# Second attention's weights split in its own opening steps; its query weights added up by POOL during the first feed-forward, which normalises in place

## The chip, the cores and the metric

One core of one Trainium2 chip. The metric is the device time of one execution in microseconds (us); lower is better. Before: 2827.17 us, the median of 3 runs (2822.68 to 2831.16).

## The reference

Two layers on x of 4 x 512 x 512 (fp32). Each layer is an attention and a feed-forward, each followed by `x = layernorm(x + ...)`. The part around the change:

```python
x = _layernorm(x + _L0_attn_ref(x, ...))
x = _layernorm(x + _L0_ffn_ref(x, lut, gate_idx, up_idx, down_idx))   # INTER = 1376
x = _layernorm(x + _L1_attn_ref(x, W_Q, W_K, W_V, W_O))
x = _layernorm(x + _L1_ffn_ref(x, w_gate_up, w_proj))

def _L1_attn_ref(x, W_Q, W_K, W_V, W_O):          # 32 query heads, 8 key/value heads, d_head 64
    q = einsum('bpd,hdk->bphk', x, W_Q); k = einsum(..., W_K); v = einsum(..., W_V)
    gq = q.reshape(b, s, n_kv, g, d_head).transpose(0, 1, 3, 2, 4)
    scores = einsum('bqgnh,bknh->bnqk', gq, k) / sqrt(64)     # sums over the group g
    pattern = softmax(where(causal, -1e5, scores))
    return einsum('bqnh,nhd->bqd', einsum('bknh,bnqk->bqnh', v, pattern), W_O)
```

The scores sum over the 4 query heads of a group, so the four blocks of W_Q can be added up once, and only 8 summed heads are projected.

## The kernel before

Everything runs on one core. `x` (128 x 16 x 512 fp32) stays in SBUF for the whole program. A matmul at fp32 precision is made of three in fp32r (`mm3`): each operand is split into a rounded high part (a copy on ACT) and a rest (a subtraction on DVE or POOL).

The program is a row of blocks, each with its own instruction list for each engine; engines meet at a block's end. In order: `load_and_transpose`, `first_attention`, `first_ffn`, `load_second`, `second_attention`, `last_ffn`.

**`first_ffn`** goes over 4 batches of 512 tokens, and in each over 11 tiles (`IT`) of the inner width. For a tile PE projects gate and up (L1132, L1135), ACT applies silu (L1187), DVE multiplies (L1247), ACT takes the high part (L1189), DVE the rest (L1249), and PE adds the tile's part of the output into PSUM (L1115). Beside it, 24 pieces in each batch of the last feed-forward's weights are quantised: ACT casts (L1197, L1198), PE sums (L1123), DVE takes six steps (L1225 to L1238), SP stores (L1078) and loads the next piece (L1088). PE waits at L1123 for ACT's cast. During batch 0 ACT and POOL also split this stage's own weights (L1177 and L1161, 1536 columns each). The layer norm of the next batch is spread over tiles 3 to 7 (`norm_between`); it writes `xn`, PE transposes `xn` (L987), and POOL copies `xn` back into `x` (`norm_keep`, L971), for which DVE waits (`n.kept`) before it adds the output to `x` (L1261). Batch 0 and batch 3 are written out; SP, POOL, PE, ACT and DVE go over the batches between in hardware loops (`Fori`).

**`load_second`**, a block of its own, loads seven 1 MB arrays (L1290): four blocks of W_Q, then W_K, W_V, W_O. DVE adds the four blocks (L1309, 3 additions of 128 x 2048), ACT copies the high parts of the four weights (L1300), DVE subtracts (L1312). SP also clears the semaphores of an earlier stage there (`clear_old`).

**`second_attention`** then opens with constants on DVE (L1766 to L1770), the layer norm of batch 0 (`norm_vector`: L925, L929, L932; the square root is ACT's, L976; L940, L943), 16 transposes on PE (L1579), ACT's and DVE's split of the transposed x (L1642, L1714), and the projections of q, k and v for the first pair of heads (L1458). ACT evacuates them (L1634, L1638, L1628), POOL takes the rests (L1596), SP copies halves of the results (`stack`, L1428) into the score operands, and the pipeline of heads starts: scores (L1510), mask (L1730), maximum, exponentials (L1658), transposes, values. Project-out (`project_out`) first happens in batch 1's steps.

Of the kernel before, what the change touches and what calls it, by code (L numbers as in the profile page):

```python
# [14 lines left out]
P = 128  # L15
# [6 lines left out]
GQ = 4  # L22
# [994 lines left out]
def first_ffn(s, whi, wlo):  # L1017
    nc = s.nc
    w32 = s.w32_d.rearrange("p c n -> p (c n)")
    with ExitStack() as ctx:  # L1020
        sb = lambda name, shape, dt=F32: ctx.enter_context(nc.sbuf_tensor(name, shape, dt))
        sem = lambda name: s.semaphore(name)
        n = Norm(nc, ctx, "d", semaphore=sem)
        xn = sb("d_xn", [P, QT, D])
# [30 lines left out]
        q_out = [sem(f"d_q_out{i}") for i in range(2)]  # L1055
        block = ctx.enter_context(nc.Block())

# [7 lines left out]
        def _(sp):  # L1065
# [13 lines left out]

            def batch(b, before):  # L1080
                for q in range(PPB):
# [19 lines left out]
        def _(pe):  # L1101
            def batch(b, after):
# [24 lines left out]
                for it in range(IT):  # L1127
# [10 lines left out]
                    if after and it == IT - 1:  # L1138

                        pe.wait_ge(silu_done, IT * b + IT)  # L1140
                        transpose_tensor(s, n, xn, b + 1, pe, (0, 1))
                    if it >= 1:
                        finish(it - 1)
                if after:
                    transpose_tensor(s, n, xn, b + 1, pe, (2, 3))
# [4 lines left out]
            transpose_tensor(s, n, xn, 0, pe)  # L1150
            batch(0, True)
            with pe.Fori(1, B - 1) as b:
# [4 lines left out]
        def _(pool):  # L1157
# [8 lines left out]
            norm_keep(s, n, xn, 0, pool)  # L1166
            for it in range(2, IT):
                weight_rest(it)
            with pool.Fori(1, B) as b:
                norm_keep(s, n, xn, b, pool)  # L1170

        @block.scalar
        def _(act):
# [33 lines left out]
            with act.Fori(1, B - 1) as b:  # L1207
# [4 lines left out]
        def _(dve):  # L1212
# [3 lines left out]
            def batch(b, after):  # L1216
# [24 lines left out]
                for it in range(IT):  # L1241
# [9 lines left out]
                    if after:  # L1251
                        norm_between(s, n, xn, b + 1, dve, it - NORM_IT)
# [4 lines left out]
                dve.wait_ge(n.kept, QT * b + QT)  # L1257
# [5 lines left out]
            norm_vector(s, n, lambda t: s.x[:, t, :], xn, 0, dve)  # L1263
            transpose_vector(s, n, xT, 0, dve)
            with dve.Fori(0, B - 1) as b:
# [6 lines left out]


def load_second(s, w):
    nc = s.nc
    with ExitStack() as ctx:
        cols = KT * D
        raw = ctx.enter_context(nc.sbuf_tensor("e_raw", [P, 7, cols], F32))
        raw_in = [ctx.enter_context(nc.semaphore(f"e_raw_in{i}")) for i in range(7)]
        summed = ctx.enter_context(nc.semaphore("e_summed"))  # L1280
        hi_done = ctx.enter_context(nc.semaphore("e_hi_done"))
        lo_done = ctx.enter_context(nc.semaphore("e_lo_done"))
        block = ctx.enter_context(nc.Block())
        slot = [0, 4, 5, 6]

        @block.sync
        def _(sp):
            blocks = [s.w_q_d[g] for g in range(GQ)] + [s.w_k_d, s.w_v_d, s.w_o_d]
# [842 lines left out]
```

## Time and profile before

| | |
|---|---|
| runs, median (lowest, highest) | 2827.17 us (2822.68, 2831.16) |
| profiled execution, own time | 2822.36 us |
| its span, first to last instruction | 2820.6 us |
| time around the span | 1.76 us |
| busy: PE, DVE, ACT, POOL | 88%, 72%, 55%, 44% |
| mean granted TensorE clock | 0.966 |
| first feed-forward | about 1494 to 1960 us of the span |
| `load_second` | 1960.3 to 1986.0 us |
| second attention | 1986.0 to 2418.4 us |

Times in the rows are microseconds from the start of the span unless marked ns. An engine's idle time before an instruction stands in brackets with what ended it.

### The profile page before, as it was taken

To read this page: it belongs to the slowest core of one execution; us is meant where nothing else is said; L and a number is where in the kernel's file an instruction comes from. 1 tells how busy PE (TensorE), PEld (TensorE's weight loads), DVE (VectorE), ACT (ScalarE), POOL (GpSimd) and SP (SyncE) were. 2 spreads that over 40 slices of the span, in tenths; PEclk is the share of its full clock that TensorE was granted. 3 is DMA by queue.
4 is the path that set the end of the run, shared out by engine and by line. 5 is a ranking of instruction groups with operands and counts; after the bars stand their busy time and mean duration, and the time that the engine had idled before them with its cause. 6 is when DMAs were issued, how large, how long until landed. Compare 5 with 4: busy or idle time off the path is not lost. (4 is left out here: it accounts for less than half of the span.)

```text
span 2820.6 us, 38376 instructions
## 1 busy us (share of the span) xinstructions
PE 2494.2 (88%) x12364; PEld 1931.1 (68%) x12364; DVE 2018.4 (72%) x3277; ACT 1561.8 (55%) x3725; POOL 1237.0 (44%) x1100
## 2 busy tenths in 40 slices
PE   4899998999989999999985899996599999799997
PEld 3677776777767767677664666774477877588886
DVE  2788888888888888888884777766477767344544
ACT  2676777776777677676763332321476666342331
POOL 2766766666666566766663300000011211245443
PEclk9999999999999999999998999998699999899999
DMA  3212222122221221222212211112223322110000
GB/s 108 60 50 57 61 53 60 50 57 61 53 61 50 57 61 46 68 50 57 60 46 98 83 45 45 47 42 107 75 68 69 74 60 46 51 40 16 15 0 30
DMA packets 106868, 157.71 MB, mean 56 GB/s; under 512 B 14784, under 2 KB 52160, under 8 KB 105792
## 3 DMA queue, kind: packets, MB, share of 16 engines
q1 hardware_dynamic: 106688, 155.47, 20.5%
q8 instruction: 93, 1.52, 0.2%
q14 instruction: 87, 0.71, 0.1%
HBM read 59.86 MB, written 19.01 MB: 28 GB/s over the span
## 5 line engine op out<-in xcount | busy, mean ns | idle before, releaser
L827 DVE TENSOR_TENSOR b_pT_lo<-T,b_pT_hi 128x512 fp32r<-128x512 f32 x512 | 328.7, 682 | 85.3 <-ACT b_pT_hi L704 83.3
L780 DVE TENSOR_REDUCE b_mx<-S 128x2 f32<-128x1024 f32 x256 | 311.8, 1218 | 78.2 <-PE S L436 78.1
L673 ACT ACTIVATE b_probs<-S,b_nm 128x512 f32<-128x512 f32 x512 | 351.2, 700 | 0.0
L450 PE MATMUL T<-ident,b_probs 128*128 128x128 f32 x2048 | 273.2, 277 | 18.0 <-ACT b_probs L673 17.8
L704 ACT CAST b_pT_hi<-T 128x512 fp32r<-128x512 f32 x512 | 274.6, 587 | 21.3 <-PE T L450 15.8
L450 PEld LDWEIGHTS T<-ident,b_probs 128*128 128x128 f32 x2048 | 242.6, 143 | 63.8 <-ACT b_probs L673 32.5
L467 PE MATMUL O<-b_pT_hi,b_v 128*128 128x512 f32 x512 | 221.5, 433 | 27.2 <-DVE b_pT_lo L827 27.1
L502 POOL TENSOR_TENSOR b_rope_x<-b_rope_x,b_cos 128x512 f32<-128x512 f32 (+1 forms) x98 | 161.8, 1651 | 170.1 <-DVE b_rope_s L808 169.9
L1596 POOL TENSOR_TENSOR e_lo<-e_m,e_hi 128x512 fp32r<-128x512 f32 x32 | 41.2, 1286 | 385.4 <-ACT e_hi L1638 385.4
L467 PE MATMUL O<-b_pT_lo,b_v 128*128 128x512 f32 x512 | 205.6, 402 | 0.0
L436 PE MATMUL S<-b_kl,b_qs 128*128 128x512 f32 x512 | 182.4, 437 | 0.0
L328 PE MATMUL M<-xT_hi,b_wq_hi 128*128 128x512 f32 x392 | 165.5, 422 | 15.0 <-POOL b_wq_lo L553 11.8
L429 PE MATMUL S<-b_kh,b_qs 128*128 128x512 f32 x512 | 163.9, 401 | 9.4 <-DMA b_qs<-b_rope_l 9.4
L531 POOL TENSOR_TENSOR b_o_lo<-b_o,b_o_hi 128x512 fp32r<-128x512 f32 x64 | 82.7, 1292 | 197.2 <-ACT b_o_hi L682 197.2
L510 POOL TENSOR_TENSOR b_rope_l<-b_rope_x,b_rope_h 128x512 fp32r<-128x512 f32 (+1 forms) x98 | 129.3, 1319 | 80.5 <-ACT b_rope_h L633 80.5
L656 ACT ACTIVATE b_over<-b_mx,b_nsink_g 128x2 f32<-128x2 f32 x256 | 75.7, 296 | 159.8 <-DVE b_mx L780 159.1
L328 PE MATMUL M<-xT_hi,b_wq_lo 128*128 128x512 f32 x392 | 158.5, 404 | 0.0
L328 PE MATMUL M<-xT_lo,b_wq_hi 128*128 128x512 f32 x392 | 156.8, 400 | 0.0
L467 PEld LDWEIGHTS O<-b_pT_hi,b_v 128*128 128x128 f32 x512 | 98.5, 192 | 81.9 <-DVE b_o L793 36.0
L1986 DVE TENSOR_TENSOR f_h<-f_silu,O 128x512 f32<-128x512 f32 x64 | 44.0, 687 | 152.3 <-PE O L1873 135.5
L1926 POOL TENSOR_TENSOR f_square<-f_h 128x512 f32<-128x512 f32 x60 | 62.5, 1041 | 161.3 <-DVE f_h L1986 161.3
L506 POOL TENSOR_TENSOR b_rope_x<-b_rope_x,b_rope_s 128x512 f32<-128x512 f32 (+1 forms) x98 | 125.5, 1281 | 14.8 <-POOL b_rope_s L503 0.4
(254 smaller groups left out, 7205.2 us busy)
## 6 DMA issues: line engine op xcount, KB each, us to landing
b_qs<-b_rope_h SPq DMA_DIRECT2D x130, 128.0 KB, 2.3
b_qs<-b_rope_l SPq DMA_DIRECT2D x130, 128.0 KB, 2.3
d_q_raw<-in_w_ternary SPq DMA_DIRECT2D x96, 128.0 KB, 2.1
b_idx<-in_idx SPq DMA_DIRECT2D x33, 260.0 KB, 2.7
b_kh<-b_rope_h SPq DMA_DIRECT2D x66, 128.0 KB, 2.3
b_kl<-b_rope_l SPq DMA_DIRECT2D x66, 128.0 KB, 2.3
w<-b_wsel SPq DMA_DIRECT2D x32, 260.0 KB, 2.0
e_kh<-e_hi SPq DMA_DIRECT2D x64, 128.0 KB, 2.4
```

The source lines that it names most:

```text
L328: ins = nc.tensor.matmul(s.M[:], *products[i], start=i == 0, stop=i == len(products) - 1)
L429: nc.tensor.matmul(s.S[:, bank, :], qs[:, h, P * t:P * (t + 1)], kh[:, b % 2, :], start=True, stop=False)
L436: last = nc.tensor.matmul(s.S[:, bank, :], qs[:, h, P * t:P * (t + 1)], kl[:, b % 2, :], start=False, stop=True)
L450: last = nc.tensor.transpose(s.T[:, i, P * t:P * (t + 1)], probs[:, head % 2, t, P * kt:P * (kt + 1)], s.ident[:])
L467: last = nc.tensor.matmul(s.O[:], v[:, par, 2 * c + i, :], pT[part][:, i, :], start=c + i + part == 0, stop=c + i + part == 3)
L502: nc.gpsimd.tensor_tensor(rope_x[rows, :], rope_x[rows, :], cos[rows, :], ALU.mult).then_inc(rope_cos, 1)
L506: nc.gpsimd.tensor_tensor(rope_x[rows, :], rope_x[rows, :], rope_s[rows, :], ALU.add).then_inc(rope_r, 1)
L510: nc.gpsimd.tensor_tensor(rope_l[rows, :], rope_x[rows, :], rope_h[rows, :].bitcast(F32), ALU.subtract).then_inc(rope_lo, 1)
L673: last = nc.scalar.activation(probs[:, h % 2, t, :], s.S[:, 2 * ((st - 1) % 2) + i, :], ACT.Exp, bias=nm[:, h % 2, t:t + 1], scale=SCALE, ...
L704: nc.scalar.copy(pT[0][:, i, :], s.T[:, i, :]).then_inc(t_hi, 1)
L780: nc.vector.reduce_max(mx[:, st % 2, :], s.S[:, 2 * (st % 2):2 * (st % 2) + 2, :], AX.X).then_inc(mx_done, 1)
L827: nc.vector.tensor_tensor(pT[1][:, i, :], s.T[:, i, :], pT[0][:, i, :].bitcast(F32), ALU.subtract).then_inc(t_lo, 1)
```

## The change

In `first_ffn` the norm writes into the rows of `x` themselves: `xn`, POOL's copies and DVE's wait for them go. The loops over batches are written out. SP loads the first block of W_Q (1 MB, tile `wq_sum`) after batch 0, and in batches 1 and 2 loads 24 pieces of 128 x 256 of the other three blocks; POOL adds each to `wq_sum`.

The block `load_second` goes. In `second_attention` ACT first copies the high part of the query weights, POOL subtracts, and W_K, W_V, W_O come through `probs` and are split by ACT and DVE between the opening steps. DVE's norm comes ahead of the constants. `vT`, `m32` and `o32` now lie in `wq_sum`. The semaphores of `first_ffn` are cleared in `second_attention` and those of `second_attention` in `last_ffn`, both by SP.

```diff
-def first_ffn(s, whi, wlo):
+WQ_PIECES = 8
+WQ_COLS = KT * D // WQ_PIECES
+def first_ffn(s, whi, wlo, wq_sum):
...
-        n = Norm(nc, ctx, "d", semaphore=sem)
-        xn = sb("d_xn", [P, QT, D])
+        n = Norm(nc, ctx, "d", keeps=False, semaphore=sem)
+        wq_part = sb("d_wq_part", [P, WQ_COLS])
...
+            def load_wq(i):
+                g, part = divmod(i, WQ_PIECES)
+                cols = slice(WQ_COLS * part, WQ_COLS * (part + 1))
+                if i > 0:
+                    sp.wait_ge(wq_added, i)
+                sp.dma_start(wq_part[:], s.w_q_d[g + 1].rearrange("p k n -> p (k n)")[:, cols]).then_inc(wq_part_in, 16)
...
                     if q >= 3 or before:
                         store(b, q - 3)
+                    if b in (1, 2) and q % 2 == 1 and (b - 1) * 12 + q // 2 < WQ_PIECES * (GQ - 1):
+                        load_wq((b - 1) * 12 + q // 2)
             batch(0, False)
-            with sp.Fori(1, B) as b:
+            sp.dma_start(wq_sum[:], s.w_q_d[0].rearrange("p k n -> p (k n)")).then_inc(wq_in, 16)
+            for b in range(1, B):
                 batch(b, True)
...
-            with pe.Fori(1, B - 1) as b:
+            for b in range(1, B - 1):
                 batch(b, True)
...
-            norm_keep(s, n, xn, 0, pool)
             for it in range(2, IT):
                 weight_rest(it)
-            with pool.Fori(1, B) as b:
-                norm_keep(s, n, xn, b, pool)
+            pool.wait_ge(wq_in, 16)
+            for i in range(WQ_PIECES * (GQ - 1)):
+                cols = slice(WQ_COLS * (i % WQ_PIECES), WQ_COLS * (i % WQ_PIECES + 1))
+                pool.wait_ge(wq_part_in, 16 * (i + 1))
+                if i >= WQ_PIECES:
+                    pool.wait_ge(wq_added, i)
+                nc.gpsimd.tensor_tensor(wq_sum[:, cols], wq_sum[:, cols], wq_part[:], ALU.add).then_inc(wq_added, 1)
...
-                dve.wait_ge(n.kept, QT * b + QT)
...
-def load_second(s, w):
...
-def second_attention(s, w):
+def second_attention(s, w, pool_of_rows):
...
# SP
+            sp.dma_start(probs[:, 0], s.w_k_d).then_inc(w_in[0], 16)
+            sp.dma_start(probs[:, 1], s.w_v_d).then_inc(w_in[1], 16)
             sp.dma_start(spread[...], s.causal_d).then_inc(causal_in, 16)
+            sp.wait_ge(w_lo[1], 1)
+            sp.dma_start(probs[:, 0], s.w_o_d).then_inc(w_in[2], 16)
+            s.clear_old(sp)
...
# PE
             for name, bank in (("q", s.M[:]), ("k", s.O[:]), ("v", s.S[:, 3, :])):
                 freed.clear()
+                pe.wait_ge(w_lo["qkv".index(name)], 1)
                 project(name, 0, 0, 12, bank)
...
# POOL
+            pool.wait_ge(w_hi, 1)
+            nc.gpsimd.tensor_tensor(w[1][:, 0].rearrange("p k n -> p (k n)"), wq_sum[:],
+                                    w[0][:, 0].rearrange("p k n -> p (k n)").bitcast(F32), ALU.subtract).then_inc(w_lo[0], 1)
             qk_rest(0)
...
# ACT
+                if c == 0 and head < 2:
+                    act.wait_ge(w_lo[2 if head else 3], 1)
...
+            def weight_split(i):
+                act.wait_ge(w_in[i - 1], 16)
+                nc.scalar.copy(w[0][:, i], probs[:, (i - 1) % 2]).then_inc(w_hi, 1)
+            nc.scalar.copy(w[0][:, 0].rearrange("p k n -> p (k n)"), wq_sum[:]).then_inc(w_hi, 1)
             norm_scalar(s, n_, 0, act)
             for kt in range(KT):
                 turned_high(0, kt, s.T[:, kt % 2, :])
+            weight_split(1)
+            weight_split(2)
             for name, bank in (("q", s.M[:]), ("k", s.O[:]), ("v", s.S[:, 3, :])):
                 evacuate(name, 0, bank)
+            weight_split(3)
...
# DVE
+            def weight_rest(i):
+                dve.wait_ge(w_hi, i + 1)
+                nc.vector.tensor_tensor(w[1][:, i], probs[:, (i - 1) % 2], w[0][:, i].bitcast(F32),
+                                        ALU.subtract).then_inc(w_lo[i], 1)
+            norm_vector(s, n_, lambda t: s.x[:, t, :], s.x[:, 0:QT, :], 0, dve)
             nc.vector.memset(ignore[:], IGNORE).then_inc(consts, 1)
...
-            norm_vector(s, n_, lambda t: s.x[:, t, :], s.x[:, 0:QT, :], 0, dve)
             for kt in range(KT):
                 turned_low(0, kt, s.T[:, kt % 2, :])
+            weight_rest(1)
+            weight_rest(2)
             v_split(0)
+            weight_rest(3)
...
# last_ffn, SP
             for it in range(HT):
+                if it == 2:
+                    s.clear_old(sp)
```

ACT's and DVE's loops over batches in `first_ffn` are written out in the same way as PE's.

## Rows read from the trace of the kernel before

**Rows 1.** The page, busy time of each engine.

```profile
PE 2494.2 (88%) x12364; PEld 1931.1 (68%) x12364; DVE 2018.4 (72%) x3277; ACT 1561.8 (55%) x3725; POOL 1237.0 (44%) x1100
```

**Rows 2.** By tile, `e_raw`: ns min/median/max, first and last start (us).

```profile
L1290 SPq DMA_DIRECT2D e_raw<-in_w_q x4: 349/422/654, 1960.3 to 1961.6; - x4
L1300 ACT CAST w_hi<-e_raw x4: 1892/1893/1897, 1974.9 to 1980.3; 128x2048 fp32r<-128x2048 f32 x4
L1312 DVE TENSOR_TENSOR w_lo<-e_raw,w_hi x4: 2282/2283/2291, 1976.9 to 1983.5; 128x2048 fp32r<-128x2048 f32 x4
L1309 DVE TENSOR_TENSOR e_raw<-e_raw x3: 2291/2292/2293, 1967.7 to 1972.6; 128x2048 f32<-128x2048 f32 x3
...
DMA to landing us min/median/max: 4.7/10.9/16.7
```

**Rows 3.** Timeline, 1957 to 2024: start, duration, engine, line, instruction, idle before.

```profile
1957.56 2.47 DVE L1261 TENSOR_TENSOR x<-x,S 128x512 f32<-128x512 f32 x4
...
1987.94 2.47 DVE L925 BATCH_NORM_STATS2 en_stats<-x 128x6 f32<-128x512 f32 x4
...
1990.77 0.17 DVE L932 TENSOR_SCALAR en_var<-en_mv 128x4 f32<-128x4 f32 x1
...
1991.42 1.91 DVE L943 TENSOR_SCALAR x<-x,en_mv,en_rstd 128x512 f32<-128x512 f32 x4
1993.48 1.94 PE L1579 MATMUL T<-ident,x 128*128 128x128 f32 x8 [39.02 <-DVE x L943]
...
1997.97 0.59 ACT L1642 CAST e_xT_hi<-T 128x512 fp32r<-128x512 f32 x1 [0.27 <-PE T L1579]
...
2004.86 0.59 ACT L1634 COPY e_m<-M 128x512 f32<-128x512 f32 x1 [6.30 <-PE M L1458]
...
2007.50 0.51 SPq L1428 DMA_DIRECT2D e_qs<-e_hi  x1
...
2012.31 0.58 ACT L1628 COPY e_vT<-S 128x512 f32<-128x512 f32 x1
...
2021.88 0.43 DVE L1730 COPY_PREDICATED S<-e_causal,e_ignore 128x256 f32<-128x256 uint16 x1 [6.76 <-PE S L1514]
```

**Rows 4.** Timeline, 1563 to 1575: a norm step of batch 0 beside POOL.

```profile
1567.30 3.49 POOL L1161 TENSOR_TENSOR ffn_lo<-ffn_lo,ffn_hi 128x1536 fp32r<-128x1536 f32 x1 [6.80 <-ACT ffn_hi L1177]
...
1568.14 2.67 DVE L932 TENSOR_SCALAR dn_var<-dn_mv 128x4 f32<-128x4 f32 x1
```

**Rows 5.** Timeline, 1495 to 1512: the first feed-forward's opening.

```profile
1500.99 6.79 POOL L1161 TENSOR_TENSOR ffn_lo<-ffn_lo,ffn_hi 128x1536 fp32r<-128x1536 f32 x2 [15.07 <-ACT ffn_hi L1177]
...
1504.52 5.51 DVE L943 TENSOR_SCALAR d_xn<-x,dn_mv,dn_rstd 128x512 f32<-128x512 f32 x4
1508.24 2.82 POOL L971 COPY x<-d_xn 128x512 f32<-128x512 f32 x4 [0.45 <-DVE d_xn L943]
```

**Rows 6.** Who waited for whom on SP's queue, 1490 to 1510: us, times, longest.

```profile
SPq L1085 <- ACT ffn_hi L1177: 1.3, 1, 1.3
```

**Rows 7.** Windows, first to last silu of batches 0, 2 and 3.

```profile
core 0: us, PE busy (x) PEld busy (x) DVE busy (x) ACT busy (x) POOL busy (x), PEclk, DMA share, GB/s
1518.89:1625.47 106.58, 89.44 (x370) 66.97 (x369) 78.28 (x154) 40.11 (x74) 33.69 (x13) 0.95 0.26 79
...
1749.59:1836.54 86.95, 84.18 (x370) 63.93 (x369) 63.66 (x158) 27.97 (x66) 2.96 (x4) 1.00 0.16 45
1853.35:1942.24 88.89, 85.55 (x370) 65.03 (x369) 59.48 (x145) 25.19 (x63) 0.00 (x0) 0.98 0.17 47
```

**Rows 8.** The page's costliest groups: busy us, mean ns, idle before.

```profile
L1596 POOL TENSOR_TENSOR e_lo<-e_m,e_hi 128x512 fp32r<-128x512 f32 x32 | 41.2, 1286 | 385.4 <-ACT e_hi L1638 385.4
```

**Rows 9.** Timeline, 1757 to 1770: one tile of batch 2.

```profile
1760.59 0.69 DVE L1247 TENSOR_TENSOR d_h<-d_silu,O 128x512 f32<-128x512 f32 x1 [0.54 <-PE O L84]
...
1762.14 0.41 ACT L1198 ACTIVATE d_q_abs<-d_q_raw 128x256 bf16<-128x256 f32 x1
...
1763.12 0.28 PE L1123 MATMUL M<-d_q_abs,d_blocks 128*128 128x256 bf16 x1
```

More of the change, by code:

```diff
@@ L1206, in _ @@
             batch(0, True)
-            with act.Fori(1, B - 1) as b:
+            for b in range(1, B - 1):
                 batch(b, True)
@@ L1361, in second_attention @@
         sb = lambda name, shape, dt=F32: ctx.enter_context(nc.sbuf_tensor(name, shape, dt))
-        sem = lambda name: ctx.enter_context(nc.semaphore(name))
-        n_ = Norm(nc, ctx, "e", keeps=False)
+        sem = lambda name: s.semaphore(name)
+        n_ = Norm(nc, ctx, "e", keeps=False, semaphore=sem)
         xT = [sb(f"e_xT_{m}", [P, KT, L], F32R) for m in ("hi", "lo")]
-        m32 = sb("e_m32", [P, L])
+        wq_sum = pool_of_rows
+        vT, m32 = wq_sum[:, 0:L], wq_sum[:, L:2 * L]
+        o32 = wq_sum[:, 2 * L:4 * L].rearrange("p (two n) -> p two n", two=2)
         hi = sb("e_hi", [P, L], F32R)
@@ L1385, in second_attention @@
         causal_in = sem("e_causal_in")
+        w_in = [sem(f"e_w_in_{x}") for x in "kvo"]
+        w_hi = sem("e_w_hi")
+        w_lo = [sem(f"e_w_lo_{x}") for x in "qkvo"]
         consts = sem("e_consts")
@@ L1627, in evacuate @@
                         act.wait_ge(v_m, g)
-                    nc.scalar.copy(vT[:], bank).then_inc(vT_in, 1)
+                    nc.scalar.copy(vT, bank).then_inc(vT_in, 1)
                     return
@@ L1633, in evacuate @@
                     act.wait_ge(qk_lo, r)
-                nc.scalar.copy(m32[:], bank).then_inc(m_in, 1)
+                nc.scalar.copy(m32, bank).then_inc(m_in, 1)
                 act.wait_ge(m_in, r + 1)
@@ L1637, in evacuate @@
                     act.wait_ge(stacked, 192 * (r // 2) + 64 * (r % 2))
-                nc.scalar.copy(hi[:], m32[:]).then_inc(qk_hi, 1)
+                nc.scalar.copy(hi[:], m32).then_inc(qk_hi, 1)
             def turned_high(b, kt, bank):
@@ L2047, in build @@
             first_attention(s, xT_hi, xT_lo)
-        with ExitStack() as c:
-            whi, wlo = (c.enter_context(nc.sbuf_tensor(f"ffn_{n}", [P, LUT_COLS], F32R)) for n in ("hi", "lo"))
-            s.begin()
-            first_ffn(s, whi, wlo)
-            s.drop_old()
-        with ExitStack() as c:
-            w = [c.enter_context(nc.sbuf_tensor(f"w2_{n}", [P, 4, KT, D], F32R)) for n in ("hi", "lo")]
-            load_second(s, w)
-            s.drop_old()
-            second_attention(s, w)
+        with ExitStack() as kept:
+            wq_sum = kept.enter_context(nc.sbuf_tensor("wq_sum", [P, KT * D], F32))
+            with ExitStack() as c:
+                whi, wlo = (c.enter_context(nc.sbuf_tensor(f"ffn_{n}", [P, LUT_COLS], F32R)) for n in ("hi", "lo"))
+                s.begin()
+                first_ffn(s, whi, wlo, wq_sum)
+                s.drop_old()
+            with ExitStack() as c:
+                w = [c.enter_context(nc.sbuf_tensor(f"w2_{n}", [P, 4, KT, D], F32R)) for n in ("hi", "lo")]
+                s.begin()
+                second_attention(s, w, wq_sum)
+                s.drop_old()
         with ExitStack() as c:
```

63 lines of the change are left out of this document (16 added, 47 removed).

## The prediction

> **What bounds the kernel now.** I read the page first. PE is busy for 88% of the span and no other engine for more than 72% [rows 1], so time can come only from stretches in which PE stands, or from PE's clock. The largest such stretch is in the timeline where the first feed-forward ends and the second attention begins [rows 3]. PE stood for 39.02 us ahead of its first transpose at 1993.48, and DVE's last addition of the feed-forward ended at 1957.56 + 2.47 = 1960.03. `load_second` lies between. The view by tile shows what it does [rows 2]: loads from 1960.3 on, which land after 4.7 to 16.7 us; DVE's three additions from 1967.7 to 1972.6 + 2.3; four copies on ACT from 1974.9; four subtractions on DVE, the last ending at 1983.5 + 2.3 = 1985.8. Then the second attention opens. From the first load at 1960.30 to PE's first transpose it is 33.18 us. That stretch is what the change shortens. The feed-forward itself is bound by PE: a tile takes 86.95 / 10 = 8.7 us in batch 2, with PE busy for 84.18 of 86.95 us [rows 7].
>
> **The change, part by part.** All times below count from the start of the new block, which I call zero and set at 1960.3 as before.
>
> *What goes.* The whole of `load_second`, 25.7 us from 1960.3 to the 1986.0 at which the next block begins. Its loads, 3 x 2.29 us of additions, 4 x 1.89 of copies and 4 x 2.28 of subtractions [rows 2] must reappear elsewhere.
>
> *The new chain to PE's first transpose.* DVE goes straight into the norm. Before, it took from 1987.94 to 1990.77 + 0.17 = 1990.94 for statistics and variance, 3.0 us [rows 3], so the variance would be ready at 3.1 or so. But ACT copies 2048 columns from the start (1.89 us [rows 2]), and POOL then subtracts 2048 columns, beginning at about 1.96. The trace has no POOL subtraction of 2048 columns. The nearest rows are 3.49 us and 6.79 / 2 = 3.40 us for 1536 columns [rows 4, 5] and 1.29 us for 512 [rows 8]. I take 3.49 x 2048 / 1536 = 4.65 us, so POOL ends at 6.6. The variance step of DVE does not run beside such a POOL instruction: four columns took 2.67 us in batch 0, from 1568.14 to 1570.81, and POOL's subtraction ended at 1570.79 [rows 4]. So I let the variance end at 6.6. From its end to PE's first transpose it was 1993.48 - 1990.94 = 2.54 us [rows 3]: square root, reciprocal, four normalisations. PE starts at 9.2. The gain is 33.2 - 9.2 = **24.0 us**.
>
> Bounds: if POOL didn't hold DVE at all, PE would start at 3.1 + 2.5 = 5.6, a gain of 27.6. If POOL took twice as long, PE would start at 13.8, a gain of 19.4. I take the middle one because the same instruction pair is in [rows 4].
>
> *W_K, W_V, W_O.* They are loaded at zero and land by about 8 us even at twice the shortest landing of 4.7 [rows 2]; nobody reads them before 14. To see the cover I stay on the clock of before, where the rest of the opening keeps its place behind PE's first transpose (that is, 24.0 later than it will be). ACT's last copy of the transposed x ends at 1998.56, and its next task, evacuating q, begins at 2004.86 after 6.30 idle [rows 3]. Two copies of 1.89 us end at 2002.4: 2.5 us to spare. DVE's subtractions then run from 2000.5 to 2002.8 and 2005.1. The projection of k begins at about 2004.6, when that of q ends, so W_K's rest has 1.8 us to spare, and v comes 12 matmuls later. W_O is loaded behind W_K's rest, at 2002.8, and lands by about 2008; ACT is free after 2012.31 + 0.58 = 2012.9 and copies until 2014.8. DVE is free from 2021.88 - 6.76 = 2015.1, subtracts until 2017.4, and the next thing waited for on it is the mask at 2021.88: 4.5 us to spare [rows 3]. The exponentials' wait for that rest comes behind the mask. So: nothing. With all this cover gone it would be 3 x 1.89 + 3 x 2.28 = 12.5 us.
>
> *SP's queue.* Between W_O's load and the first copy of the queries, due at 2007.50 [rows 3], SP now clears 39 semaphores. At the first feed-forward's opening it cleared 54 and issued four loads between 1494 and 1499.7 (it then still waited 1.3 us for the copy that POOL's 1500.99 followed [rows 5, 6]), at most 0.1 us each. 39 take at most 3.9, from 2003.3 to 2007.2. Covered, narrowly; uncovered by one or two tenths at worst. The 49 cleared in `last_ffn` follow its first two loads, while ACT widens those. I put them at nothing, at most 4.9 us if the third tile of weights waited for them.
>
> *The first feed-forward's opening.* DVE's four normalisations took 5.51 us there [rows 5], against 1.91 for four undisturbed ones [rows 3]. The first stands behind POOL's subtractions until 1507.78, as before; POOL's copies back to `x` from 1508.24 on go [rows 5]. After 1507.78 three normalisations at 0.48 remain, ending at 1509.3 to 1509.5 in place of 1510.03. Gain **0.5 us**, between 0 and 0.7. In the other batches neither POOL's copies nor DVE's wait for them is ever what PE waits for: nothing.
>
> *The loops written out.* Batch 3 was straight code already and took 88.89 us against 86.95 for batch 2 in a loop [rows 7]; its PE clock was 0.98, not 1.00, and one wait of PE made the rest. I take nothing for steady tiles. It could be 2 x 1.9 = 3.9 us if those 1.9 belonged to straight code.
>
> *24 loads and additions in batches 1 and 2.* A POOL addition of 256 columns has no row either. From 1.29 us for 512 and 3.49 for 1536 [rows 4, 8], 2.15 ns a column, it is 0.74 us, 24 of them 17.8 us, on an engine that is nearly free (2.96 of 86.95 us [rows 7]). What they can cost is DVE's time: while POOL works, DVE's steps with the quantised pieces stand. In a tile of batch 2 DVE waits 0.54 us for PE ahead of its multiplication, and ACT's first cast ends at 1762.55, 0.57 ahead of PE's sum at 1763.12 [rows 9]. Together 1.1 us of slack in each tile against one addition of 0.74, hardly more than one to a tile (24 in 22 tiles). So nothing on PE. The loads (128 KB each) and the 1 MB behind batch 0 stand ahead of SP's piece loads, which run three pieces ahead, over 8 us: nothing.
>
> **The sum:** 24.0 + 0.5 = 24.5 us. The profiled execution took 2822.36 us, so it becomes 2797.9. It lay 4.8 us under the median of the runs shown, and the median becomes 2827.2 - 24.5 = **2802.7 us**.
>
> **Rivals.**
>
> *POOL's additions reach PE.* Batch 0 speaks for it: it took 106.58 us, 19.6 more than batch 2, with 33.69 us of POOL work, nearly all weight subtractions [rows 7]. At that rate, 19.6 / 33.7 = 0.58 us of PE time for each us of POOL, 17.8 us cost 10.3 and the median comes to 2813. If each addition went through in full it would be 17.8 and 2820.5, which is still faster than before. Against it: POOL's pieces there are 3.4 us long, over the 1.1 us of slack, ACT does 1.5 us copies besides, and these are 0.74. The Trainium skill speaks against the move too: "Perfetto Trace Analysis", Optimizing Scalar/DVE Operations, says that GpSimd and DVE share a port, so that moving operations between the two might not help. By that rule the sum would be this rival's; by the slack of the rows it is mine.
>
> *The splits in the opening are not covered.* The cover of W_K's rest is only 1.8 us, and a POOL instruction beside DVE's subtraction could eat it. In full it costs 12.5 us: 2815.
>
> *Straight code is what made batch 0 slow.* Then batches 1 and 2 each take on its 19.6 us, 39 in all, and the median comes to 2842, slower than before. It decides from 12.3 us a batch on. Batch 3, straight as well, at 88.89 us speaks strongly against it [rows 7].
>
> **How the numbers follow.** My forecast 0.83, the additions 0.08, the splits 0.05, straight code 0.03, something else 0.01. The forecast's own range is the opening's 19.4 to 27.6 us, the feed-forward's 0 to 0.7, and 3.9 lost to straight code: from 2827.2 - 28.3 = 2798.9 to 2827.2 - 15.5 = 2811.7. The runs before lay 4.5 us under and 4.0 over their median, which I allow below, where the middle of my bounds is likelier than their ends: 2796 to 2811. Half of the second and third rivals lies inside. Within 0.3% (8.5 us), about what a measurement of this kernel can tell from no change, comes only the additions in full: 0.02. Slower: 0.03. Faster: 0.95.
>
> **What the changed profile would show.** PE's idle ahead of its first transpose in the second attention falls from 39.0 to 15 us. DVE's variance step there is long and ends with POOL's subtraction of 2048 columns, 4.5 to 4.8 us. The projection of k begins right behind that of q, and the mask keeps its distance of 28.4 us from the first transpose (2021.88 - 1993.48). First to last silu stays at 87 us in batches 1 and 2. The prediction is wrong if that grows by a microsecond a batch or more, if POOL's subtraction is over 6 us, or if PE waits for DVE ahead of k or for SP's copies ahead of the first scores.

## The result, and the profile after

The changed kernel took 2793.55 us (median of 4 runs, 2784.50 to 2799.34), the kernel before on the same chip 2824.93 (4 runs, 2817.33 to 2831.16): ratio 0.9893, 95% interval 0.9869 to 0.9917. It is faster, as forecast. The time lies 2.5 us under the range's low end of 2796.0, 9.2 under the forecast. Of these 9.2 us, 2.2 come from the kernel before, whose median moved from 2827.17 to 2824.93 with a fourth run; the gain is 31.4 us where I forecast 24.5. As a ratio the forecast was 1 - 24.5 / 2824.9 = 0.9913, inside the interval. The profiled execution, the fastest of the four, took 2784.50 us; its span is 2782.7.

I began with the page, busy time by engine. PE's instructions are as many as before [rows 1] and POOL has gained.

```profile
PE 2483.1 (89%) x12364; PEld 1923.9 (69%) x12364; DVE 2008.8 (72%) x3273; ACT 1559.0 (56%) x3725; POOL 1248.5 (45%) x1109
```

Then the timeline of the changed kernel: the first feed-forward's normalisations (first row, against [rows 5]), then the new opening (against [rows 2, 3]).

```profile
1491.08 4.87 DVE L943 TENSOR_SCALAR x<-x,dn_mv,dn_rstd 128x512 f32<-128x512 f32 x4
...
1943.95 2.47 DVE L1285 TENSOR_TENSOR x<-x,S 128x512 f32<-128x512 f32 x4
1946.71 1.90 ACT L1680 CAST w_hi<-wq_sum 128x2048 fp32r<-128x2048 f32 x1 [6.34 <-PEq L1024]
...
1948.69 4.50 POOL L1604 TENSOR_TENSOR w_lo<-wq_sum,w_hi 128x2048 fp32r<-128x2048 f32 x1 [118.97 <-ACT w_hi L1680]
1949.94 3.27 DVE L932 TENSOR_SCALAR en_var<-en_mv 128x4 f32<-128x4 f32 x1
1953.70 1.92 DVE L943 TENSOR_SCALAR x<-x,en_mv,en_rstd 128x512 f32<-128x512 f32 x4
1955.67 1.97 PE L1571 MATMUL T<-ident,x 128*128 128x128 f32 x8 [14.78 <-DVE x L943]
...
1961.65 0.76 PE L1447 MATMUL M<-e_xT_hi,w_hi 128*128 128x512 f32 x1 [1.49 <-DVE e_xT_lo L1720]
1962.61 4.49 DVE L1774 TENSOR_TENSOR w_lo<-e_probs,w_hi 128x2048 fp32r<-128x2048 f32 x2 [1.11 <-ACT w_hi L1678]
...
1968.64 0.47 SPq L1412 DMA_DIRECT2D e_qs<-e_hi  x1
...
1983.19 0.43 DVE L1736 COPY_PREDICATED S<-e_causal,e_ignore 128x256 f32<-128x256 uint16 x1 [4.80 <-PE S L1507]
```

This is the predicted chain. POOL subtracts for 4.50 us and ends at 1953.19; DVE's variance step, four columns, begins at 1949.94 and ends with it, at 1953.21; PE starts at 1955.67. From DVE's last addition (1946.42) that is 9.25 us; before it was 1993.48 - 1960.03 = 33.45 [rows 3]. The Trainium skill ("SBUF — State Buffer", Who interferes with whom) says that GpSimd and some forms of DVE's scalar operations and casts use one port pair, each for the whole of its instruction. The trace agrees: a step that takes 0.17 us alone took 3.27 here.

Where did 2820.6 - 2782.7 = 37.9 us go? Each trace is split at the same instructions: DVE's last addition of the first attention (L803), of the first feed-forward, PE's first transpose, and the last addition of the second attention.

| stage | before | after | difference |
|---|---|---|---|
| up to the first attention's end, code not changed | 1494.05 | 1481.18 | -12.87 |
| first feed-forward | 465.98 | 465.24 | -0.74 |
| opening, to PE's first transpose | 33.45 | 9.25 | -24.20 |
| rest of the second attention | 424.62 | 424.24 | -0.38 |
| last feed-forward | 402.50 | 402.79 | +0.29 |

A third of the difference stands in a stage that the diff does not touch. The windows below show that stage and the batches of the first feed-forward (against [rows 7]); first the changed kernel, then the one before. Columns as in [rows 7].

```profile
0.00:1481.18 1481.18, 1324.10 (x7004) 1007.55 (x7004) 1210.98 (x1792) 1013.57 (x2608) 940.97 (x869) 0.99 0.22 58
...
1504.96:1609.26 104.30, 87.93 (x370) 65.97 (x369) 77.58 (x154) 40.11 (x75) 31.13 (x9) 0.97 0.25 81
1627.54:1716.67 89.13, 85.61 (x370) 65.03 (x369) 64.02 (x157) 27.97 (x66) 8.10 (x11) 0.98 0.20 59
1735.83:1823.35 87.52, 84.08 (x370) 63.99 (x370) 62.50 (x155) 27.97 (x65) 7.50 (x11) 1.00 0.21 59
1841.55:1928.63 87.08, 84.13 (x370) 64.03 (x370) 57.99 (x143) 25.20 (x62) 0.00 (x0) 1.00 0.16 46
```

```profile
0.00:1494.05 1494.05, 1334.58 (x7004) 1015.50 (x7004) 1214.33 (x1792) 1015.66 (x2608) 940.67 (x869) 0.98 0.22 58
```

The same 7004 matmuls kept PE busy 10.5 us longer before, at a lower mean clock. And the batch that takes 89.13 us has a clock of 0.98, as batch 3 had at 88.89 before. So there are three questions. Is the 12.87 the change's doing, or does it come and go with the clock? What do the additions cost? Which of the covered work is really covered?

### The profile page after: what moved, and what is told of

The parts are those of the page before. It is cut to its first block and busy times, and to the rows that moved or that the text cites. A ratio compares the mean times of both kernels' runs of the same rounds, so it can differ in the third digit from the quotient of the medians.

```text
span 2782.7 us, 37513 instructions
## 1 busy us (share of the span) xinstructions
PE 2483.1 (89%) x12364; PEld 1923.9 (69%) x12364; DVE 2008.8 (72%) x3273; ACT 1559.0 (56%) x3725; POOL 1248.5 (45%) x1109
## 5 line engine op out<-in xcount | busy, mean ns | idle before, releaser
L1589 POOL TENSOR_TENSOR e_lo<-wq_sum,e_hi 128x512 fp32r<-128x512 f32 x32 | 41.5, 1295 | 211.5 <-ACT e_hi L1634 211.5
```

## The experiments

Ratios are to the kernel before on the same chip, with 95% intervals.

| run | ratio | this, us | before, us | span of its profile |
|---|---|---|---|---|
| e1_after_again | 0.9916 (0.9891 to 0.9941) | 2804.38 | 2826.84 | 2801.5 |
| e2_before_again | 0.9999 (0.9985 to 1.0014) | 2827.15 | 2826.84 | 2817.4 |
| e3_no_additions | 0.9910 (0.9888 to 0.9931) | 2802.43 | 2826.84 | 2803.4 |
| e4_pool_after_norm | 0.9891 (0.9871 to 0.9911) | 2795.32 | 2826.84 | 2793.9 |
| e5_feed_forward_alone | 0.9991 (0.9980 to 1.0003) | 2819.88 | 2820.88 | 2823.2 |
| e6_additions_four_times | 0.9915 (0.9888 to 0.9941) | 2798.76 | 2820.88 | 2802.7 |
| e7_splits_uncovered | 0.9917 (0.9895 to 0.9938) | 2797.82 | 2820.88 | 2798.3 |
| e8_root_first | 0.9836 (0.9813 to 0.9858) | 2776.21 | 2820.88 | 2778.7 |
| e9_subtraction_in_halves | 0.9858 (0.9837 to 0.9878) | 2781.89 | 2821.21 | 2780.7 |
| e10_after_third | 0.9908 (0.9886 to 0.9930) | 2797.18 | 2821.21 | 2794.3 |
| e11_mask_cast_later | 0.9846 (0.9820 to 0.9873) | 2776.07 | 2820.62 | 2770.4 |

**e1, e2, e10: both kernels again.** The changed kernel twice, the one before once, no line edited.

> The changed kernel once more. Theory A (the opening is the gain, the rest is spread of stages that the change leaves alone): the opening, from DVE's last addition of the first feed-forward to PE's first transpose of the second attention, is again 9.2 to 9.4 us (33.45 before), and the first attention's stage, which took 12.9 us less in the first trace of the changed kernel, comes out anywhere between the 1481 and 1494 us of the two traces so far. The ratio over five rounds is about 0.9913 (2825 - 24.5). Theory B (the change makes the first attention faster too): that stage ends at 1481 us again and the ratio is about 0.987.

> The kernel before, against itself: what the measurement and the traces spread with nothing changed. Theory A: the first attention's stage is not tied to 1494 us, it comes out as low as in the changed kernel as likely as not; single times spread over 10 us or more. Theory B: the stage stays at 1494 us within 2 us. Ratio 1.000 in both.

> The changed kernel a third time. Theory A (gain 24 us, the first 31.4 us was spread of the untouched stages): ratio 0.9905 to 0.992, the first attention's stage between 1481 and 1502 us and the longer the more 10 us windows of it have a granted clock under 0.95 (about 1.9 us each), the opening 9.2 us. Theory B (the change also shortens untouched stages): ratio 0.987 to 0.989, that stage under 1486 us.

Measured: the medians of the changed kernel lie 22.5 us (e1) and 24.0 us (e10) under the kernel before, where the first measurement gave 31.4. The opening is 9.24 us in both, the first attention's stage 1495.10 and 1491.16, not 1481.18. The kernel before, traced again in e2, took 1486.63 in that stage, 7.4 less than in its first trace, with the same code. What follows: the 24.2 us of the opening come back every time, the 12.87 do not, and theory B fails in all three runs.

Thirteen traces were taken that share the first attention's code. Its stage took 1481.18 (after), 1482.07 (e11), 1486.63 (e2), 1490.10 (e8), 1490.26 (e6), 1490.82 (e4), 1491.16 (e10), 1491.69 (e7), 1492.00 (e9), 1494.05 (before), 1495.10 (e1), 1495.43 (e5) and 1502.45 (e3). The spread is 21 us, nearly the size of the effect under study. Of the stage's windows of 10 us from 144 us on, those with a granted clock under 0.95 number 2, 3, 8, 8, 8, 10, 9, 10, 9, 11, 13, 12 and 13, in the same order. A straight line through them gives 1.56 us for each, with a correlation of 0.94. (Counted from 24 us on, the correlation is 0.82; before 144 us PE is busy for only two thirds of the time.)

The traces' records of the granted clock say it more closely. From 144 us to the stage's end the mean clock was 0.9962 in the changed kernel, 0.9874 in the one before and 0.9812 in e3. Length times what is missing to 1 is 5.1, 17.1 and 25.6 us of full-speed time lost. Over the thirteen traces each microsecond lost so goes with 1.0 us of the stage's length, with a correlation of 0.97. So a lower granted clock accounts for 12.0 of the 12.87 us. It does not follow the kernel: the changed one lost 5.1, 15.4 (e10) and 20.5 us (e1), the one before 17.1 and 13.7 (e2).

Windows of e3, and of the changed kernel, at one place:

```profile
0.00:1502.45 1502.45, 1341.37 (x7004) 1019.84 (x7004) 1216.21 (x1792) 1016.14 (x2608) 941.65 (x869) 0.98 0.22 57
...
474.00:484.00 10.00, 7.58 (x37) 5.78 (x36) 7.62 (x11) 5.88 (x15) 8.19 (x8) 0.83 0.42 118
```

```profile
474.00:484.00 10.00, 9.78 (x54) 7.98 (x54) 7.53 (x11) 7.39 (x20) 7.40 (x8) 1.00 0.27 67
```

In e3 the timeline shows PE idle for 2.42 us just there, behind DVE's rest of v:

```profile
478.04 1.11 PE L341 MATMUL M<-ident,b_spread 128*128 128x128 f32 x4 [2.42 <-DVE b_v L815]
```

The changed kernel has the same wait at the same step, with no fall of the clock behind it:

```profile
474.22 0.65 PE L341 MATMUL M<-ident,b_spread 128*128 128x128 f32 x4 [2.40 <-DVE b_v L815]
```

The four transposes took 1.11 us in one, at the lower level of 1.2 GHz, and 0.65 in the other, at 2.4. All thirteen traces have this wait of 2.4 to 3.0 us here, and the clock fell behind it in six (before, e3, e5, e7, e9, e10) and stayed at 1.00 in seven. A clock that falls, or doesn't, behind one recurring wait is what the traces show. No run removes that wait, so its part in the spread is not shown.

**e3: no additions.** It leaves out the additions and their loads, so that the second attention's queries are projected with the first block of W_Q alone.

```diff
-                    if b in (1, 2) and q % 2 == 1 and (b - 1) * 12 + q // 2 < WQ_PIECES * (GQ - 1):
-                        load_wq((b - 1) * 12 + q // 2)
...
-            for i in range(WQ_PIECES * (GQ - 1)):
...
-                nc.gpsimd.tensor_tensor(wq_sum[:, cols], wq_sum[:, cols], wq_part[:], ALU.add).then_inc(wq_added, 1)
```

> Leaves out the 24 loads and additions of the other three blocks of the query weights, so it projects with the first block alone. Theory A (slack covers them): the first to last silu of batches 1 and 2 stays within 1 us of the changed kernel's 89.1 and 87.5 us, the time equal to the changed kernel's within 2 us. Rival (they reach PE at 0.58 us for each us of POOL work): 10 us faster than the changed kernel, batches 1 and 2 each 5 us shorter.

Windows, first to last silu of batches 1 and 2, without additions:

```profile
1651.60:1738.89 87.29, 84.34 (x370) 64.13 (x370) 62.72 (x157) 27.98 (x66) 0.00 (x0) 1.00 0.16 46
...
1758.06:1845.06 87.00, 84.05 (x370) 63.89 (x369) 61.55 (x155) 27.99 (x65) 0.00 (x0) 1.00 0.15 44
```

Ratio 0.9910 against 0.9916: no gain that can be measured. Batch 2 is 0.5 us shorter than the changed kernel's 87.52, both at a clock of 1.00. Batch 1 ran at 0.98 in the changed kernel and at 1.00 here; its partner at 0.98 is e5 below, also without additions, with 88.54 us against 89.13. What follows: at one clock the additions cost 0.5 to 0.6 us a batch, about 1.1 us in all. My theory holds, the rival of 5 us a batch does not.

**e6: each addition four times.** The query weights then hold four times the last three blocks.

```diff
-                    sp.wait_ge(wq_added, i)
+                    sp.wait_ge(wq_added, 4 * i)
...
-                if i >= WQ_PIECES:
-                    pool.wait_ge(wq_added, i)
-                nc.gpsimd.tensor_tensor(wq_sum[:, cols], wq_sum[:, cols], wq_part[:], ALU.add).then_inc(wq_added, 1)
+                for j in range(4):
+                    if i + j > 0:
+                        pool.wait_ge(wq_added, 4 * i + j)
+                    nc.gpsimd.tensor_tensor(wq_sum[:, cols], wq_sum[:, cols], wq_part[:], ALU.add).then_inc(wq_added, 1)
```

> The changed kernel with each of the 24 additions made four times (so the sum is not the reference's): 3.0 us of POOL in a tile in place of 0.74. Theory (a tile has 1.1 us of slack on DVE and ACT before PE waits): what lies over the slack reaches PE, up to 1.9 us in each of 22 tiles, batches 1 and 2 together 20 to 42 us longer, if the additions fall in DVE's steps with two operands in SBUF; less where they fall beside its waits. Rival (PE is not sensitive to POOL's work at all, and batch 0 is slow by ACT's copies and straight code): less than 5 us.

```profile
1639.32:1729.62 90.30, 84.73 (x370) 64.16 (x370) 71.15 (x156) 27.96 (x66) 33.68 (x43) 1.00 0.20 59
...
1749.08:1839.08 90.00, 84.48 (x370) 63.96 (x370) 69.73 (x154) 27.97 (x66) 32.80 (x42) 1.00 0.20 58
```

These are the windows of batches 1 and 2. POOL now works 33.68 us in a batch, as in batch 0 before [rows 7], and still the batch is only some 3 us longer than without additions, at the same clock of 1.00, where batch 0 was 19.6 longer than batch 2. DVE's busy time rose from 62.72 to 71.15 us: it is held, and little of it reaches PE. The two batches together are 6.0 us longer than in e3 for 66.5 us of POOL, 0.09 us for each microsecond. The whole feed-forward took 472.84 us against 466.89 in e1, 5.9 us for 72 more additions of 0.74 us, 53 us of POOL: 0.11 (and some 1.5 us more if e6's batch 1 had not run at 1.00, where e1's ran at 0.98). The rate of 0.58 that my rival took from batch 0 fails, and so did my theory's own expectation that four in a row must break through a slack of 1.1 us a tile. Either the cover is larger than the two waits that I added up, or a few additions rarely meet a due step; no run here tells these apart.

**e5: the first feed-forward's part alone** (in place, straight code, no additions), with `load_second` kept.

```diff
 # in the changed kernel: load_second back, no wq_sum, no splits in the opening
-def first_ffn(s, whi, wlo, wq_sum):
+def first_ffn(s, whi, wlo):
...
+            load_second(s, w)
```

> The kernel before with only the first feed-forward's share of the change: the norm in place, no copies back, the loops over batches written out. No query weights are loaded there, and the block that loads and splits the second attention's weights stays. Theory: 0.5 us in the feed-forward's opening (DVE's four normalisations 4.9 us in place of 5.51), nothing else; ratio 0.9998, the opening of the second attention 33.5 us as before, the whole feed-forward 465 to 470 us. Rival (straight code costs what batch 0 costs over batch 2): the feed-forward 20 to 39 us longer, ratio 1.007 or more.

Windows of e5, first to last silu of batches 0, 1 and 3:

```profile
1520.90:1625.14 104.24, 87.90 (x370) 65.88 (x369) 77.57 (x154) 40.10 (x75) 31.11 (x9) 0.97 0.26 81
1643.42:1731.96 88.54, 85.59 (x370) 64.99 (x369) 62.42 (x157) 27.98 (x65) 0.00 (x0) 0.98 0.15 45
...
1857.59:1944.61 87.02, 84.07 (x370) 63.89 (x369) 57.03 (x141) 25.20 (x62) 0.00 (x0) 1.00 0.15 44
```

And batches 0 and 1 of e2, the kernel before:

```profile
1513.89:1619.85 105.96, 88.57 (x370) 66.41 (x370) 78.43 (x154) 40.11 (x75) 33.73 (x13) 0.97 0.26 79
1638.28:1726.79 88.51, 85.72 (x370) 65.07 (x369) 62.90 (x157) 27.97 (x66) 2.95 (x4) 0.98 0.16 45
```

The ratio 0.9991 can't be told from no change. Looped or straight, a batch of steady tiles takes 87.0 us at a clock of 1.00 and 88.5 at 0.98: straight code costs nothing, and of the 1.9 us of batch 3 that I kept as a bound about 1.5 were clock. Batch 0 is 1.7 us shorter at one clock of 0.97. What went there are POOL's four copies and DVE's wait for them (33.73 to 31.11 us of POOL), and DVE's loop, which began at batch 0 in the kernel before; no run takes these apart.

One part of the expectation failed: the opening of the second attention took 35.53 us, not 33.5. The first two blocks of W_Q landed later behind their issue. In e5, then in the kernel before:

```profile
1971.46 4.71 DVE L1307 TENSOR_TENSOR e_raw<-e_raw 128x2048 f32<-128x2048 f32 x2 [9.05 <-DMA e_raw<-in_w_q]
```

```profile
1967.70 4.70 DVE L1309 TENSOR_TENSOR e_raw<-e_raw 128x2048 f32<-128x2048 f32 x2 [7.67 <-DMA e_raw<-in_w_q]
```

DVE waited 1.4 us longer for them, and 0.7 us longer for the mask's load. Why loads landed later there stays open.

**e7: the cover of the splits taken away.** ACT copies the high parts of W_K and W_V ahead of three of its four copies of the transposed x.

```diff
-            for kt in range(KT):
-                turned_high(0, kt, s.T[:, kt % 2, :])
+            turned_high(0, 0, s.T[:, 0, :])
             weight_split(1)
             weight_split(2)
+            for kt in range(1, KT):
+                turned_high(0, kt, s.T[:, kt % 2, :])
```

> The changed kernel with ACT's copies of W_K and W_V put behind the first of the four transposed tiles, not behind the last. Theory (in the changed kernel these copies are free only because ACT has nothing to do behind the last tile): the two copies of 1.86 us stand on the chain of transposes, the first projection begins 9 to 9.8 us after PE's first transpose in place of 5.98, the rest of the opening follows, total 3 to 4 us more than the changed kernel. Rival (ACT isn't on that chain): no change.

ACT's timeline in e7:

```profile
1969.46 3.70 ACT L1678 CAST w_hi<-e_probs 128x2048 fp32r<-128x2048 f32 x2
1973.06 1.07 ACT L1638 CAST e_xT_hi<-T 128x512 fp32r<-128x512 f32 x2
```

The first projection's matmul came 9.21 us after PE's first transpose instead of 5.98, the mask 30.84 instead of 27.5 to 28.7. The ratio can't show 3.2 us; the trace does: the copies, moved, delay everything behind them. What follows: in the changed kernel those 3.71 us of copies really are hidden, where the prediction had them.

**e4: POOL's subtraction behind the norm**, to see whether it is what holds the variance.

```diff
             pool.wait_ge(w_hi, 1)
+            pool.wait_ge(n_.xn_done, QT)
```

> The changed kernel with POOL's subtraction of the query weights made to wait until DVE has normalised batch 0. Theory (the subtraction holds DVE's variance step, 3.27 us in place of 0.17): the variance step is back at 0.17 to 0.2 us, PE's first transpose comes 2.9 to 3.1 us sooner after the feed-forward's last addition (6.2 to 6.4 us in place of 9.25), and q's projection isn't held up, since POOL ends at about 10.7 us and q begins at 12.2. Total 3 us less than the changed kernel. Rival (DVE's variance step is long for another reason): it stays at 3.3 us, nothing gained; or q's projection waits for POOL instead and the gain is given back.

Timeline of e4:

```profile
1961.23 0.17 DVE L932 TENSOR_SCALAR en_var<-en_mv 128x4 f32<-128x4 f32 x1
...
1963.86 1.97 PE L1571 MATMUL T<-ident,x 128*128 128x128 f32 x8 [11.68 <-DVE x L943]
1963.95 4.51 POOL L1605 TENSOR_TENSOR w_lo<-wq_sum,w_hi 128x2048 fp32r<-128x2048 f32 x1 [122.94 <-DVE x L943]
...
1966.56 1.99 DVE L1783 CAST e_causal<-e_spread 128x128 uint16<-128x128 int32 x1 [1.74 <-DMA e_spread<-in_causal]
...
1972.66 0.76 PE L1447 MATMUL M<-e_xT_hi,w_hi 128*128 128x512 f32 x1 [1.49 <-DVE e_xT_lo L1721]
```

The variance step takes 0.17 us again and PE starts 6.16 us after the feed-forward's last addition, 3.1 earlier: it was POOL that held it. But the projection comes 8.80 us behind the first transpose: 14.96 us in all against 15.22. The gain is given back. DVE first waits 1.74 us for the mask's load, which stands behind two loads of 1 MB and lands 7.7 us after its issue (1.7 in the kernel before, where nothing stands ahead of it); then its cast, 0.23 us elsewhere, takes 1.99 beside POOL, and the transposed x waits behind it. The timed ratio, 0.9891, can't be told from e1's.

**e8: the square root first, everywhere.** e4's edit, and in both feed-forwards' openings ACT's square root ahead of its weight copies. In the first, ACT's copies of the transposed x also go ahead of its second weight copy.

```diff
+            norm_scalar(s, n, 0, act)
             weight_split(0)
-            weight_split(1)
-            norm_scalar(s, n, 0, act)
             transpose_scalar(s, n, xT, 0, act)
+            weight_split(1)
             batch(0, True)
...
+            norm_scalar(s, n, 0, act)
             widen(0)
             widen(1)
-            norm_scalar(s, n, 0, act)
```

> The kernel in which POOL's subtraction waits for the norm, and in both feed-forwards ACT's square root of the opening norm put ahead of its copies of weights. Theory (the norm's last steps wait in both openings for a square root that stands behind weight copies, and in the first then for POOL's port): the first feed-forward's PE starts 8 to 9.6 us sooner, the last one's 4 to 5 us; 12 to 14.5 us in all over the kernel with the waiting subtraction, ratio to the kernel before about 0.986 to 0.985. Rival (the weights' landing and splitting are the true limit of both openings): 3 us or less, since the first projections then wait for POOL's or ACT's weights.

Timeline of e8, first feed-forward:

```profile
1493.76 0.20 ACT L976 ACTIVATE dn_dev<-dn_var 128x4 f32<-128x4 f32 x1
1494.21 1.92 DVE L943 TENSOR_SCALAR x<-x,dn_mv,dn_rstd 128x512 f32<-128x512 f32 x4
...
1496.28 1.94 PE L987 MATMUL T<-ident,x 128*128 128x128 f32 x8 [6.90 <-DVE x L943]
```

The root comes 3.7 us after the stage before instead of 9.7, and so the four normalisations are done before POOL's first subtraction starts at 1496.83: they fell from 4.87 to 1.92 us. PE starts 6.18 us after the stage before instead of 15.1; in the last feed-forward 6.84 instead of 12.1. The stages are 456.46 and 398.50 us against 466.9 and 402.9 in e10. The ratio is 0.9836.

**e9 and e11: e8 with the opening's remaining waits.** In e9 the query weights' copy and subtraction go in two halves, the second behind the norm. In e11 the mask's cast goes behind DVE's second weight rest.

```diff
# e9, POOL; ACT's copy likewise
+            for half in range(2):
+                cols = slice(KT // 2 * D * half, KT // 2 * D * (half + 1))
+                pool.wait_ge(w_hi, half + 1)
+                if half == 1:
+                    pool.wait_ge(n_.xn_done, QT)
# e11, DVE
-            dve.wait_ge(causal_in, 16)
-            nc.vector.tensor_copy(causal[:], ...).then_inc(consts, 1)
             for kt in range(KT):
...
             weight_rest(2)
+            dve.wait_ge(causal_in, 16)
+            nc.vector.tensor_copy(causal[:], ...).then_inc(consts, 1)
```

> The kernel with the square roots first, and with ACT's copy and POOL's subtraction of the query weights in two halves of 1024 columns, POOL's second half behind the norm. Theory (POOL's one long subtraction either holds DVE's variance step, as in the changed kernel, or makes q's projection wait, as in the kernel where it waits for the norm): the first half ends at about 3.5 us after the block's start, the variance step is at most 0.5 us long, PE's first transpose comes 6.2 to 6.6 us after the feed-forward's last addition, and q's projection 6.0 us behind it, not 8.8: 12.2 to 12.6 us in place of 15.0, 2.5 us less in all than the kernel with the square roots first. Rival: half a subtraction holds the norm's four normalisations or the transposed x's rests instead, and it stays at 15 us.

> The kernel with the square roots first (POOL's one subtraction behind the norm), and DVE's cast of the mask, with its wait for the mask's load, moved behind the rests of W_K and W_V. Theory (there q's projection came 8.8 us behind PE's first transpose not because it waits for POOL's subtraction, but because DVE's cast waited 1.7 us for the mask, whose load stands behind two of 1 MB, and was then held by POOL for 1.99 us in place of 0.23, with the transposed x's rests behind it): q's projection begins 6.0 us after PE's first transpose, 12.1 to 12.3 us after the feed-forward's last addition in place of 14.95, 2.8 us less in all than with the square roots first, ratio to the kernel before 0.983 to 0.985. Rival (the projection waits for POOL's subtraction itself): still 8.8 us.

Timeline of e9, then of e11:

```profile
1952.22 2.35 POOL L1608 TENSOR_TENSOR w_lo<-wq_sum,w_hi 128x1024 fp32r<-128x1024 f32 x1 [118.12 <-ACT w_hi L1687]
1954.33 0.27 DVE L932 TENSOR_SCALAR en_var<-en_mv 128x4 f32<-128x4 f32 x1
...
1959.61 0.23 DVE L1789 CAST e_causal<-e_spread 128x128 uint16<-128x128 int32 x1 [1.61 <-DMA e_spread<-in_causal]
```

```profile
1944.80 1.97 PE L1571 MATMUL T<-ident,x 128*128 128x128 f32 x8 [11.68 <-DVE x L943]
...
1947.32 1.97 PE L1571 MATMUL T<-ident,x 128*128 128x128 f32 x8 [0.55 <-DVE e_xT_lo L1721]
...
1950.78 0.76 PE L1447 MATMUL M<-e_xT_hi,w_hi 128*128 128x512 f32 x1 [1.49 <-DVE e_xT_lo L1721]
```

From the last addition to the first projection it is 14.96 us in e4 and e8, 13.15 in e9 (6.25 + 6.90; the wait for the mask's load is left) and 12.12 in e11 (6.14 + 5.98). What follows: load and cast of the mask were what gave e4's gain back, not a wait for POOL's subtraction, as the rivals of e4 and e11 had it. But none of this is seen at the end of the second attention. Opening and rest of it together took 433.20 us in e11, 433.64 in e8, 433.86 in e9, 433.49 in e4 and in the changed kernel alike, and 436.44 in e1 without an edit, so the 2 to 3 us at the first projection are smaller than what the rest of the stage varies by. Timed, e8, e9 and e11 can't be told apart (0.9836, 0.9858, 0.9846), and all lie below the changed kernel (0.9893 to 0.9916 in three measurements). The best kernels of this study run at about 0.984 of the one before, and what sets them apart in the traces is the feed-forwards' openings.

## Why the prediction was right, and where it was wrong

**The opening, right.** Forecast 24.0 us, measured 24.20 (33.45 to 9.25). Each link held: POOL's subtraction 4.50 us (estimate 4.65), the variance held until it ends, PE 8.98 us after the block's start at 1946.69 (forecast 9.2). e4 shows the mechanism by taking it away. Both ends of my bounds, 19.4 and 27.6, were for a POOL twice as long or one that holds nothing. e4 measures the second: PE 5.9 us after the block's start, where I had 5.6.

**W_K, W_V, W_O; SP's queue, right.** The mask came 27.5 to 28.7 us after the first transpose (28.4 before), SP's first copy 12.97 and, in e1, 14.12 (14.02 before). That copy began 1.4 us behind the high part that it moves, before and after, so the clears ahead of it cost nothing. e7 shows that the cover is real, and it was narrower than I had it: W_K's rest was ready 0.9 us ahead of k's projection, not 1.8. One sum was wrong: twice the shortest landing of 4.7 us is 9.4, not 8. W_V in fact landed 8.3 us after the block's start, and nobody needed it before 14.

One of my signs of being wrong came true and says nothing: PE waits for SP's copies ahead of the first scores. It did so before, for as long, as the changed kernel's line and then that of the kernel before show:

```profile
1981.89 0.77 PE L1503 MATMUL S<-e_kh,e_qs 128*128 128x128 f32 x2 [2.65 <-DMA e_kl<-e_lo]
```

```profile
2020.55 0.80 PE L1510 MATMUL S<-e_kh,e_qs 128*128 128x128 f32 x2 [2.72 <-DMA e_kl<-e_lo]
```

**The first feed-forward's opening, right; batch 0, left out.** I had 0.5 us, between 0 and 0.7. From the start of POOL's first subtraction to PE's first transpose it is 9.18 us in both traces of the kernel before and 8.59 or 8.60 in all three of the changed one: 0.6. From the stage's start the difference looks like 1 us (16.13 and 15.88 before, 14.92, 15.12 and 15.15 after), but the rest lies ahead of that subtraction, which starts when the weights have landed, between 6.3 and 7.0 us into the stage. "In the other batches ... nothing" left a term out: batch 0 is 1.7 us shorter at one clock (e5 against e2).

**The additions, right in the sum and wrong in the margin.** Each took 0.74 us, as estimated; the tile's view of `wq_sum`, min/median/max in ns:

```profile
L1195 POOL TENSOR_TENSOR wq_sum<-wq_sum,d_wq_part x24: 729/739/749, 1627.5 to 1829.0; 128x256 f32<-128x256 f32 x24
```

They cost about 1.1 us in all where the clock is the same (e3, e5), nothing in the ratio. But I called the slack of 1.1 us "hardly more than one to a tile", and e6 put four there for 3 us a batch. The rival at 2813 (with the rule of the Trainium skill beside it) rested on a rate from batch 0, 0.58; e6 measured about 0.1. That rule says that such a move might not help; here it did, since 1.1 us bought the three additions of 2.29 us out of the opening. Something else makes batch 0 slow. It still takes 104.3 us with the change; ACT's weight copies are a candidate, and no run takes batch 0 apart.

**Straight code and `last_ffn`'s clears.** Straight code: nothing, as forecast (e5). The sentence that batches 1 and 2 stay at 87 us, and that a microsecond more would refute the prediction, was too sharp. Batch 1 took 89.13 us, so that sign came true, but batch 1 of the kernel before took 86.94 us in its first trace and 88.51 in e2, at clocks of 1.00 and 0.98 and with nothing changed. The last feed-forward's opening grew from 11.15 to 11.98, and to 12.15 and 12.17 in e1 and e10; e5, without the clears, has 11.17. I forecast nothing, so about 0.9 us is missing in the sum. The timelines of the changed kernel and of the one before show its first weights landing 0.8 us later after SP begins to issue (4.44 against 3.63):

```profile
2380.19 7.67 SPq L1875 DMA_DIRECT2D f_raw<-wq  x4
...
2384.63 2.85 ACT L1962 CAST ternary<-f_raw 128x1536 fp32r<-128x1536 bf16 x2 [20.70 <-DMA f_raw<-wq]
```

```profile
2418.37 6.86 SPq L1859 DMA_DIRECT2D f_raw<-wq  x4
...
2422.00 2.84 ACT L1946 CAST ternary<-f_raw 128x1536 fp32r<-128x1536 bf16 x2 [19.03 <-DMA f_raw<-wq]
```

The clears come behind those loads, so why they land later stays open, as in e5's opening.

**The step that failed: the range's low end.** "The runs before lay 4.5 us under and 4.0 over their median, which I allow below" took the spread from three runs. Sixteen runs of the changed kernel lie between 2782.34 and 2805.51 (median 2798.8), 32 of the one before between 2816.56 and 2833.30 (median 2824.8); the difference of these medians is 26.0, my sum 24.5. The first median was a low one, 31.4 us under the kernel before. Its fastest run is the one that was traced: there, of 37.9 us, 24.2 are the opening and 12.9 a stage that nobody edited, 12.0 of these by its clock. The other three runs have no trace, so how their time divides is not known. The range's low end lay only 2.9 us under the end of my bounds, and 2.2 us of that went with the median of the kernel before; the runs showed single times of one kernel spread over 23 us. The mechanism stood, and the range about it was too narrow. With e1's or e10's median the same range would have held, so inside or outside was partly luck. So is how well the sum fits: the terms measured above make 24.2 + 0.6 + 1.7 - 1.1 - 0.9 = 24.5 us, and the three that I had put at nothing nearly cancel. What makes the clock fall more often in one execution stays open.

## What to carry to other kernels

Split the traces at instructions that both kernels share and compare the stages that the diff leaves alone: here one of them moved by 12.9 us and would have been booked as the change's gain. When PE starts earlier, ask what is due next on every engine: 3 us won at the first transpose (e4) were lost at once to a mask that no one needed yet. And look at the order on an engine that feeds a serial chain: a square root of 0.2 us behind two weight copies cost the first feed-forward 9 us at PE's first transpose, 6.0 by coming later itself and 3.0 because the normalisations behind it then met POOL's subtractions.

## What the runs showed of the hardware

A short DVE step can be held until a long POOL subtraction ends: a variance of four columns took 3.27 us in the changed kernel and 2.67 in batch 0 before [rows 4] instead of 0.17, and a cast of 128 columns 1.99 in e4 instead of 0.23. Not every DVE step is: the four statistics (L925) took 2.47 us in the changed kernel with POOL's subtraction beginning before their end, as long as without it. POOL's subtraction or addition of fp32 took 0.74, 2.35 and 4.50 us for 256, 1024 and 2048 columns. A mask load behind two loads of 1 MB on SP's queue landed 7.7 us after its issue in e4, and 1.7 us alone. And identical code with 7004 matmuls took 1481.18 to 1502.45 us; where PE is the bound, from 144 us on, each microsecond of full-speed clock that was not granted went with 1.0 us of time. Behind one recurring PE wait of 2.4 to 3.0 us the clock fell in six of thirteen executions and stayed at 1.00 in seven.
